# Y's product with X in six fp32r products a half: X split by ScalarE and GpSimd

## The chip, the core and the metric

One core of a Trainium2 chip runs the whole program. The metric is the device time of an execution in microseconds (us): 495.49 us is the median of three runs of the kernel before (494.56 to 497.06). Times inside an execution come from one profiled execution. The engines are TensorE (PE in the rows, its weight loads PEld), VectorE (DVE), ScalarE (ACT), GpSimd (POOL) and SyncE (SP, which issues all the DMAs here).

## The reference

Sixteen batches of two arrays of 128 channels by 1024 tokens, x and a context g, pass through two layers. Layer 0 is cross attention over channels, in both directions: the attention matrices (8 heads of 16 x 16) come from sums over all tokens, and so the layer is linear in the tokens once they are known. Layer 1 is self-contained attention of g in chunks of 64 tokens with 8 heads, added to layer 0's result; then each channel is normalised over its tokens.

```python
res_p2r = xca(heads(rgb, wq_rgb), heads(geo, wk_point), heads(geo, wv_point)) @ proj_p2r.T
res_r2p = xca(heads(geo, wq_point), heads(rgb, wk_rgb), heads(rgb, wv_rgb)) @ proj_r2p.T
x = (rgb + res_p2r) + (geo + res_r2p)              # layer 0, transposed back
out = chunk_attention(g, g, g, mask) + x           # layer 1
return (out - mean(out)) / sqrt(var(out) + 1e-5)   # over the 1024 tokens
```

## The kernel before

For each batch a small chain on matrices of 128 x 128 (names M, A, S, QA, PM) turns layer 0 into two matrices: layer 0's result is Y = WYG' G + WYX' X, with G and X the batch's g and x (128 x 1024). Y is made in two halves of 512 tokens, y0 and y1. Layer 1 makes q and k (q0, q1, k0, k1) and v (V0, V1) from G, and for each chunk and head scores, a softmax and an output; the output is normalised with a reciprocal of the sums, and WO's product (wo0, wo1) gives what is added to Y.

Products that need fp32's accuracy are made in two ways. Either TensorE multiplies fp32 operands, or both operands are split into a high part in the type fp32r and the rest, and three fp32r products are added (`product`, L753 to L757: high by high, high by rest, rest by high). Before the change Y takes three fp32r products for G and one fp32 product for X (L796). G's high part Gh is made by VectorE (`high_g`, L682), its rest Gl by GpSimd (`split_g`, L270).

The order of work is written by hand. Each engine walks the batches in its own program with a function `body(at)`; a body of batch b makes layer 1's attention of batch b and the front (M to y1, q, k, V) of batch b+1, so that the fronts of the start and of the bodies 0 to 14 make 16. Attention goes in four steps s = 0 to 3 of four chunks each, and the front's pieces lie between the steps, in the order of `PLACE`:

```python
PLACE = {0: ["M", "k0", "k1", "rb1"], 1: ["A", "q0", "S", "q1", "V0"],
         2: ["QA", "wo0", "rb0", "V1", "PM"], 3: ["y0", "wo1", "y1"]}
```

In each step TensorE makes the scores (L853), then the products for the next step's maxima (L839, L843), then a shift that subtracts the maxima from the scores (L861), then the front's pieces, then the outputs (L875) and their sums (L886). ScalarE takes the exponentials (L500) behind the shift. VectorE reduces the maxima (L653), and GpSimd spreads them over the columns for the next shift (`spread_max`, L372). Every two steps VectorE turns the sums into reciprocals (`recips`): reciprocal (L659), its high part by a cast (L661), and a combination of high part and rest (L663); TensorE broadcasts them (rb0, rb1, L895) and VectorE normalises the raw outputs with them (L670). `masked` (L577) empties wo0 and wo1 into R, GpSimd's `tail` (L379) adds Y to R.

All pieces of the front and of the tail share two banks of PSUM (misc0, misc1) in turn. A piece waits until the piece two places before it has been emptied. So V1 waits for wo0's bank, which VectorE empties into R, and y1 waits for y0's bank, which ScalarE empties (L485); VectorE's instructions run in the order of its body: in step 2 the reciprocals, the maxima of step 3, R, the normalisation, V1's bias (L644) and PM's sums (L629 to L634).

X is loaded by SyncE into one buffer as soon as the y1 before has read it. Semaphores carry every dependence; `past(engine, semaphore, at, ...)` is a wait for the count that belongs to a batch.

Of the kernel before, what the change touches and what calls it, by code (L numbers as in the profile page):

```python
# [44 lines left out]
def program(nc, x, g, xT, gT, mask, mask_ck, w_first, w_second, w_third, wo, b_v, out):  # L45
    with ExitStack() as ctx:
# [6 lines left out]
        def sem(name):  # L53
            return ctx.enter_context(nc.semaphore(name))

        G = sb("G", [C, T])
        Gh, Gl = sb("Gh", [C, 2, T], F32R), sb("Gl", [C, 2, T], F32R)
        X = sb("X", [C, T])
        XT, GT = sb("XT", [C, T]), sb("GT", [C, T])
        mrow = sb("mrow", [C, HALF])  # L60

# [32 lines left out]
        rs0 = sb("rs0", [C, 2])  # L94
        ET = sb("ET", [C, 2, C])
        QAsb = Asb
        WYG, WYX = sb("WYG", [C, C]), sb("WYX", [C, C])
        WYh, WYl = sb("WYh", [C, C], F32R), sb("WYl", [C, C], F32R)

        Y = sb("Y", [C, 2, T])  # L100
        qs = sb("qs", [C, T])
# [36 lines left out]
        maskb_in = sem("maskb_in")  # L138
        x_in, g_in, turned_in = sem("x_in"), sem("g_in"), sem("turned_in")
        g_high, g_split = sem("g_high"), sem("g_split")  # L140
        wy_high, wy_split = sem("wy_high"), sem("wy_split")
        misc_ready = [sem("misc_ready0"), sem("misc_ready1")]
        misc_out = [sem("misc_out0"), sem("misc_out1")]
# [210 lines left out]
        @block.gpsimd  # L354
        def _(pool):
            pool.memset(mrow[:], 1.0).then_inc(ones_row, 1)
            pool.memset(Vz[:, 1], 0.0).then_inc(setup_pool, 1)
            pool.memset(halfneg[:], -0.5).then_inc(setup_pool, 1)
            pool.memset(epsc[:], EPS).then_inc(setup_pool, 1)
            pool.memset(Qz0[:], 0.0).then_inc(zeroed_pool, 1)  # L360
            pool.memset(Kz1[:].bitcast(F32), 0.0).then_inc(zeroed_pool, 1)
            pool.memset(Qz1[:], 0.0).then_inc(zeroed_pool, 1)
            pool.wait_ge(setup_pool, 3)
            pool.wait_ge(setup, 3)

            def spread_max(at, s):

                n = NQ * at.par + s
                for r in range(RG):
                    past(pool, mx_taken, at, 2 * NQ, 0, 2 * s + r + 1)  # L370
                    past(pool, sc_ready, at, 2 * NQ, 0, 2 * (s - 2) + r + 1)
                    nc.gpsimd.tensor_tensor(mex[:, n % 2, r], nmx[:, n % 2, r, :, None].to_broadcast([C, 2 * HR, CH]),  # L372
                                            i2b[:, None, :].to_broadcast([C, 2 * HR, CH]), ALU.mult).then_inc(m_ready, 1)

            def tail(at, j):

                evicted(pool, at, f"wo{j}")
                r = R[:, HALF * j:HALF * j + HALF]
                nc.gpsimd.tensor_tensor(r, r, Y[:, nxt(at), HALF * j:HALF * j + HALF], ALU.add).then_inc(added, 1)  # L379

            def split_od(at, j):

                past(pool, od_high, at, 2, 0, j + 1)
                nc.gpsimd.tensor_tensor(Odl[:, j], On[:, j], as32(Odh[:, j]), ALU.subtract).then_inc(od_split, 1)  # L384

            def root(at):
                past(pool, aggr_done, at, 1, 0, 0)
                nc.gpsimd.tensor_tensor(ve[:], mv[:, 1:2], epsc[:], ALU.add).then_inc(ve_done, 1)
                past(pool, ve_done, at, 1, 0, 0)
                nc.gpsimd.tensor_tensor(rstd[:], ve[:], halfneg[:], ALU.pow).then_inc(rstd_done, 1)  # L390

            def body(at):
                if at is START:
                    spread_max(At(0, 0), 0)
                    split_g(pool, following(at), 0)
                    return
                if at is None:
                    root(before(LAST))
                    root(LAST)
                    return  # L400
                more = has_front(at)
                back = not at.first(-1)
                if more:
                    split_g(pool, at, 1)
                spread_max(at, 1)
                if not at.first(-2):
                    root(before(at))
                spread_max(at, 2)
                if back:
                    split_od(before(at), 1)  # L410
                spread_max(at, 3)
                if back:
                    tail(at, 0)
                if more:
                    spread_max(following(at), 0)
                if not is_last(at):
                    split_od(at, 0)
                if back:
                    tail(at, 1)
                if more and has_front(following(at)):  # L420
                    split_g(pool, following(at), 0)

            batches(body)

        @block.scalar
        def _(act):
# [35 lines left out]
            def front(at, name):  # L462
# [18 lines left out]
                if name in ("y0", "y1"):  # L481
# [2 lines left out]
                    past(act, added, at, 2, -1, j + 1)  # L484
                    nc.scalar.copy(Y[:, n, HALF * j:HALF * j + HALF], src[:]).then_inc(out_sem(a, name), 1)  # L485

            def raw(at, j):

                past(act, pv_done, at, NQ, 0, 2 * j + 2)
                past(act, od_split, at, 2, -1, j + 1)  # L490
                nc.scalar.copy(On[:, j], PVb[:]).then_inc(raw_out, 1)
# [11 lines left out]
            def body(at):  # L503
                if at is None:
                    raw(before(LAST), 1)
                    return
                if at is START:
                    for name in START_FRONT:
                        if name[0] == "k":
                            evict_k(at, int(name[1]))  # L510
                            narrow_k(at, int(name[1]))
                        elif name[0] == "q":
                            evict_q(at, int(name[1]))
                            narrow_q(at, int(name[1]))
                        else:
                            front(at, name)
                    return
                more, back = has_front(at), not at.first(-1)
                if back:
                    raw(before(at), 1)  # L520
                exps(at, 0, 0)
                exps(at, 0, 1)
                if more:
                    front(at, "M")
                    evict_k(at, 0)
                    evict_k(at, 1)
                if more:
                    narrow_k(at, 0)
                    narrow_k(at, 1)
                exps(at, 1, 0)  # L530
                if more:
                    front(at, "A")
                    evict_q(at, 0)
                exps(at, 1, 1)
                if more:
                    evict_q(at, 1)
                    front(at, "S")
                    narrow_q(at, 0)
                    narrow_q(at, 1)
                raw(at, 0)  # L540
                exps(at, 2, 0)
                if more:
                    front(at, "QA")
                exps(at, 2, 1)
                exps(at, 3, 0)
                exps(at, 3, 1)
                if more:
                    front(at, "y0")
                    front(at, "y1")
# [4 lines left out]
        def _(dve):  # L554
# [57 lines left out]
            def front(at, name):  # L612
# [12 lines left out]
                    nc.vector.transpose(ET[:].rearrange("p a c -> p (a c)"), E0[:].rearrange("p a c -> p (a c)")).then_inc(l0_turned, 1)  # L625
                if name == "PM":
                    src = take(dve, a, name)
                    for w, dst in enumerate((WYG, WYX)):
                        ins = nc.vector.tensor_tensor(dst[:], src[:, C * w:C * w + C], ident, ALU.add)  # L629
                    ins.then_inc(out_sem(a, name), 1)  # L630
                    evicted(dve, a, name)
                    nc.vector.tensor_copy(WYh[:], WYG[:]).then_inc(wy_high, 1)
                    past(dve, wy_high, at, 1, 1, 1)
                    nc.vector.tensor_tensor(WYl[:], WYG[:], as32(WYh[:]), ALU.subtract).then_inc(wy_split, 1)  # L634
                if name in ("V0", "V1"):
                    j = int(name[1])
                    src = take(dve, a, name)
# [112 lines left out]
        def _(pe):  # L750
            pe.wait_ge(first_in, 32)

            def product(dst, wh, wl, th, tl, stop=True):  # L753

                pe.matmul(dst[:], wh, th, start=True, stop=False)  # L755
                pe.matmul(dst[:], wh, tl, start=False, stop=False)  # L756
                return pe.matmul(dst[:], wl, th, start=False, stop=stop)  # L757

            def front(at, name):
# [29 lines left out]
                if name in ("y0", "y1"):  # L789
                    if at is START:  # L790
                        pe.wait_ge(g_split, 2)
                    past(pe, x_in, at, 16, 1, 16)
                    past(pe, wy_split, at, 1, 1, 1)
                    cols = slice(HALF * int(name[1]), HALF * int(name[1]) + HALF)
                    product(dst, WYh[:], WYl[:], Gh[:, n, cols], Gl[:, n, cols], stop=False)
                    ins = pe.matmul(dst[:], WYX[:], X[:, cols], start=False, stop=True)  # L796
                if name in ("q0", "q1", "k0", "k1"):
                    w = 0 if name[0] == "q" else 1
                    cols = slice(HALF * int(name[1]), HALF * int(name[1]) + HALF)
# [198 lines left out]
```

## Time and profile before

| what | value |
|---|---|
| median of three runs | 495.49 us (494.56 to 497.06) |
| the profiled execution's own time | 495.97 us |
| span of that profile | 494.2 us |
| TensorE, matmuls | 439.2 us busy, 89% of the span |
| VectorE | 344.0 us, 70% |
| GpSimd | 271.8 us, 55% |
| ScalarE | 242.4 us, 49% |
| mean granted clock of TensorE | 0.983 of full speed |

The busy time of an engine is the sum of its instructions' times, and an instruction that has started and is held up counts as busy. A matmul's end is modelled. The chain that ended last is followed back from the last instruction of the execution, at each step to what released it; its shares say on which engine's work the end hung. An fp32 matmul of 512 columns stands in the records as two pieces, an fp32r one as a single piece.

### The profile page before, as it was taken

To read this page: it belongs to the slowest core of one execution; us is meant where nothing else is said; L and a number is where in the kernel's file an instruction comes from. 1 tells how busy PE (TensorE), PEld (TensorE's weight loads), DVE (VectorE), ACT (ScalarE), POOL (GpSimd) and SP (SyncE) were. 2 spreads that over 40 slices of the span, in tenths; PEclk is the share of its full clock that TensorE was granted. 3 is DMA by queue.
4 is the path that set the end of the run, shared out by engine and by line. 5 is a ranking of instruction groups with operands and counts; after the bars stand their busy time and mean duration, and the time that the engine had idled before them with its cause. 6 is when DMAs were issued, how large, how long until landed. Compare 5 with 4: busy or idle time off the path is not lost.

```text
span 494.2 us, 19935 instructions
## 1 busy us (share of the span) xinstructions
PE 439.2 (89%) x8538; PEld 334.3 (68%) x8602; DVE 344.0 (70%) x637; ACT 242.4 (49%) x578; POOL 271.8 (55%) x261
## 2 busy tenths in 40 slices
PE   3779998999999999999999998999999899999881
PEld 0557777777767677777767776776777777677550
DVE  6524757686776768687676868767686876778665
ACT  1417464454736445562735456373546636364430
POOL 9033553657375465737555574745557564654651
PEclk9979999999999999999999999999999999999996
DMA  8464434544454454445445453644545364434122
GB/s 258 138 149 140 105 128 94 173 101 142 150 134 176 101 173 104 163 132 139 167 99 173 103 177 121 152 156 96 172 109 197 97 163 148 100 104 84 58 76 85
DMA packets 23096, 65.91 MB, mean 133 GB/s; under 512 B 5792, under 2 KB 6176, under 8 KB 23008
## 3 DMA queue, kind: packets, MB, share of 16 engines
q1 hardware_dynamic: 23008, 64.63, 45.6%
q8 instruction: 68, 1.11, 0.9%
q14 instruction: 20, 0.16, 0.1%
HBM read 43.63 MB, written 8.39 MB: 105 GB/s over the span
## 4 chain that ended last, share of the span: by engine, by line
PE 78%; DVE 8%; ACT 6%; issue 5%; DMA 1%; POOL 0%; SPq 0%; POOLq 0%; ACTq 0%; DVEq 0%
PE sc L853 13%; PE pv L875 7%; PE misc L808 7%; PE misc L770 6%; PE misc L796 6%; PE misc L755 6%; PE dn L886 5%; PE sc L861 5%; PE misc L757 4%; PE misc L756 4%; PE mx L843 3%; PE mx L839 3%; ACT PT L500 2%; ACT ks L454 2%; DVE nmx L653 2%
## 5 line engine op out<-in xcount | busy, mean ns | idle before, releaser
L372 POOL TENSOR_TENSOR mex<-nmx,i2b 128x512 bf16<-128x512 bf16 x128 | 131.1, 1045 | 160.9 <-DVE nmx L653 160.9
L500 ACT ACTIVATE PT<-sc,nb 128x256 f32<-128x256 f32 x256 | 103.7, 476 | 149.4 <-PE sc L861 149.4
L653 DVE TENSOR_REDUCE nmx<-mx 128x8 bf16<-128x512 f32 x128 | 82.0, 682 | 14.0 <-PE mx L843 13.8
L853 PE MATMUL sc<-Qz,ks 64*64 64x128 f32 x2048 | 70.7, 275 | 0.0
L853 PEld LDWEIGHTS sc<-Qz,ks 64*64 64x64 f32 x2048 | 55.2, 132 | 13.2 <-issue 13.2
L644 DVE TENSOR_TENSOR Vz<-misc,bv 64x512 f32<-64x512 f32 x64 | 43.5, 680 | 14.3 <-PE misc L808 13.8
L875 PEld LDWEIGHTS pv<-PT,Vz 128*32 128x32 f32 x2048 | 31.7, 109 | 20.0 <-issue 12.4
L875 PE MATMUL pv<-PT,Vz 128*32 128x64 f32 x2048 | 42.7, 222 | 2.7 <-ACT PT L500 2.7
L808 PE MATMUL misc<-first,G 128*64 128x64 f32 x1024 | 36.9, 225 | 8.9 <-DVE R L577 7.7
L379 POOL TENSOR_TENSOR R<-R,Y 128x512 f32<-128x512 f32 x30 | 43.6, 1454 | 1.7 <-DVE R L577 1.7
L808 PEld LDWEIGHTS misc<-first,G 128*64 128x64 f32 x1024 | 32.4, 138 | 17.8 <-DVE R L577 9.7
L659 DVE RECIPROCAL rc<-dn 128x128 f32<-128x128 f32 x32 | 30.6, 957 | 19.4 <-PE dn L886 18.9
L485 ACT COPY Y<-misc 128x512 f32<-128x512 f32 x32 | 18.8, 587 | 51.3 <-POOL R L379 43.2
L670 DVE TENSOR_TENSOR On<-On,misc 128x512 f32<-128x512 f32 x32 | 21.8, 680 | 27.9 <-PE misc L895 27.9
L270 POOL TENSOR_TENSOR Gl<-G,Gh 128x512 fp32r<-128x512 f32 x30 | 37.5, 1270 | 5.1 <-DVE Gh L682 5.1
L886 PE MATMUL dn<-PT,third 128*32 128x128 f32 x1024 | 39.7, 273 | 0.0
L577 DVE SCALAR_TENSOR_TENSOR R<-misc,first,maskb 128x512 f32<-128x512 f32 x30 | 22.4, 746 | 23.4 <-PE misc L757 23.4
L384 POOL TENSOR_TENSOR Odl<-On,Odh 128x512 fp32r<-128x512 f32 x30 | 38.6, 1286 | 0.0
L770 PEld LDWEIGHTS misc<-GT,XT 128*128 128x128 f32 x256 | 32.3, 198 | 3.2 <-issue 1.1
L796 PE MATMUL misc<-X,WYX 128*128 128x512 f32 x64 | 33.6, 606 | 0.0
L861 PE MATMUL sc<-mex,bones 128*128 128x512 bf16 x64 | 24.3, 379 | 10.2 <-issue 10.2
L770 PE MATMUL misc<-GT,XT 128*128 128x128 f32 x256 | 32.3, 281 | 0.0
(103 smaller groups left out, 829.2 us busy)
## 6 DMA issues: line engine op xcount, KB each, us to landing
G<-g_in SPq DMA_DIRECT2D x16, 512.0 KB, 4.2
XT<-xT_in SPq DMA_DIRECT2D x16, 512.0 KB
GT<-gT_in SPq DMA_DIRECT2D x16, 512.0 KB
X<-x_in SPq DMA_DIRECT2D x16, 512.0 KB, 4.8
Qz<-qs SPq DMA_DIRECT2D x128, 64.0 KB, 2.4
maskb<-mask_in SPq DMA_DIRECT2D x16, 512.0 KB, 4.5
y_out<-R SPq DMA_DIRECT2D x15, 512.0 KB, 2.7
Kz<-kb SPq DMA_DIRECT2D x128, 32.0 KB, 2.3
```

The lines of the kernel that those rows point to most:

```text
L372: nc.gpsimd.tensor_tensor(mex[:, n % 2, r], nmx[:, n % 2, r, :, None].to_broadcast([C, 2 * HR, CH]), i2b[:, None, :].to_broadcast([C, 2 * ...
L379: nc.gpsimd.tensor_tensor(r, r, Y[:, nxt(at), HALF * j:HALF * j + HALF], ALU.add).then_inc(added, 1)
L500: nc.scalar.activation(PT[:, n % 2, c].rearrange("p (r a) q -> p r (a q)", r=RG), SC[:, :, C * c:C * c + C], ACT.Exp, bias=col).then_inc(e ...
L644: ins = nc.vector.tensor_tensor(o, s, bias, ALU.add)
L653: nc.vector.tensor_reduce(nmx[:, n % 2, r, :], MX[r][:].rearrange("p (h k) -> p h k", k=CH), AX_X, ALU.max, negate=True).then_inc(mx_taken, 1)
L770: ins = pe.matmul(dst[:, 0:C], XT[:, C * t:C * t + C], GT[:, C * t:C * t + C], start=(t == 0), stop=(t == T // C - 1))
L796: ins = pe.matmul(dst[:], WYX[:], X[:, cols], start=False, stop=True)
L808: ins = pe.matmul(dst[CH * e:CH * e + CH, CH * t:CH * t + CH], G[:, c0:c0 + CH], WQKV[:, 2, :].rearrange("p (h e d) -> p e h d", e=2, d=D) ...
L853: pe.matmul(SC[o, r, C * c:C * c + C], ks[k, par, tokens(s, c)], slots(Qz[par][k, :, tokens(s, c)], e), start=(c == 0), stop=False, skip_g ...
L861: pe.matmul(SC[:, r], bones[:].rearrange("p c k -> p (c k)"), mex[:, n % 2, r].rearrange("p h q -> p (h q)"), start=False, stop=True, skip ...
L875: pe.matmul(PVb[32 * h:32 * h + 32, c0:c0 + CH], Vz[:, par, CQ * s + c, h].rearrange("p e d -> p (e d)"), PT[:, n % 2, c, h], start=True, ...
L886: ins = pe.matmul(DN[32 * h:32 * h + 32, 0:2 * CH], gather[:, part], PT[:, n % 2, 2 * pp:2 * pp + 2, h], start=(part == 0), stop=(part == ...
```

## The change

X gets a high part and a rest as G has them. ScalarE copies X into Xh (`high_x`, 1024 columns in one instruction), at the place behind the copy of the raw output `raw(at, 0)` and ahead of the exponentials of step 2; at the start ahead of A's eviction. GpSimd subtracts (`split_x`, two instructions of 512 columns), between `split_od` and the spread of step 3; at the start as its first work. The matrices WYG and WYX become one tile WY, summed, cast and subtracted in one VectorE instruction each. Y's halves are made by two calls of `product`, six fp32r products in all, and each half waits for its half of X's rest (`x_split`) where it waited for X's landing.

```diff
-        WYG, WYX = sb("WYG", [C, C]), sb("WYX", [C, C])
-        WYh, WYl = sb("WYh", [C, C], F32R), sb("WYl", [C, C], F32R)
+        WY = sb("WY", [C, 2, C])
+        WYh, WYl = sb("WYh", [C, 2, C], F32R), sb("WYl", [C, 2, C], F32R)
+        Xh, Xl = sb("Xh", [C, T], F32R), sb("Xl", [C, T], F32R)
...
+            def split_x(at):                                   # GpSimd
+                past(pool, x_high, at, 1, 1, 1)
+                for j in range(2):
+                    cols = slice(HALF * j, HALF * j + HALF)
+                    nc.gpsimd.tensor_tensor(Xl[:, cols], X[:, cols], as32(Xh[:, cols]), ALU.subtract).then_inc(x_split, 1)
...
                 spread_max(at, 2)
                 if back:
                     split_od(before(at), 1)
+                if more:
+                    split_x(at)
                 spread_max(at, 3)
...
+            def high_x(at):                                    # ScalarE
+                past(act, x_in, at, 16, 1, 16)
+                nc.scalar.copy(Xh[:], X[:]).then_inc(x_high, 1)
...
                 raw(at, 0)
+                if more:
+                    high_x(at)
                 exps(at, 2, 0)
...
                 if name == "PM":                               # VectorE
                     src = take(dve, a, name)
-                    for w, dst in enumerate((WYG, WYX)):
-                        ins = nc.vector.tensor_tensor(dst[:], src[:, C * w:C * w + C], ident, ALU.add)
-                    ins.then_inc(out_sem(a, name), 1)
+                    nc.vector.tensor_tensor(WY[:], src[:, 0:2 * C].rearrange("p (a c) -> p a c", a=2),
+                                            ident[:, None, :].to_broadcast([C, 2, C]), ALU.add).then_inc(out_sem(a, name), 1)
                     evicted(dve, a, name)
-                    nc.vector.tensor_copy(WYh[:], WYG[:]).then_inc(wy_high, 1)
+                    nc.vector.tensor_copy(WYh[:], WY[:]).then_inc(wy_high, 1)
                     past(dve, wy_high, at, 1, 1, 1)
-                    nc.vector.tensor_tensor(WYl[:], WYG[:], as32(WYh[:]), ALU.subtract).then_inc(wy_split, 1)
+                    nc.vector.tensor_tensor(WYl[:], WY[:], as32(WYh[:]), ALU.subtract).then_inc(wy_split, 1)
...
-                    past(pe, x_in, at, 16, 1, 16)              # TensorE, y0 and y1
+                    past(pe, x_split, at, 2, 1, int(name[1]) + 1)
                     past(pe, wy_split, at, 1, 1, 1)
                     cols = slice(HALF * int(name[1]), HALF * int(name[1]) + HALF)
-                    product(dst, WYh[:], WYl[:], Gh[:, n, cols], Gl[:, n, cols], stop=False)
-                    ins = pe.matmul(dst[:], WYX[:], X[:, cols], start=False, stop=True)
+                    product(dst, WYh[:, 0], WYl[:, 0], Gh[:, n, cols], Gl[:, n, cols], stop=False)
+                    ins = product(dst, WYh[:, 1], WYl[:, 1], Xh[:, cols], Xl[:, cols], start=False)
```

## Rows read from the trace of the kernel before

**Rows 1.** The page, part 4: the chain that ended last, by engine.
```profile
PE 78%; DVE 8%; ACT 6%; issue 5%; DMA 1%; POOL 0%; SPq 0%; POOLq 0%; ACTq 0%; DVEq 0%
```
**Rows 2.** The chain in order of time: start, us, what.
```profile
31.82 1.71 PE misc L796 x2
...
170.01 0.38 PE sc L861
170.39 0.23 PE misc L755
...
171.08 0.86 PE misc L796 x2
...
173.58 0.86 PE misc L796 x2
...
199.69 0.86 PE misc L796 x2
```
**Rows 3.** Timeline of ScalarE: start, us, line, operation, count [idle before it].
```profile
170.43 1.56 ACT L500 ACTIVATE PT<-sc,nb 128x256 f32<-128x256 f32 x4 [5.41 <-PE sc L861]
171.97 0.59 ACT L485 COPY Y<-misc 128x512 f32<-128x512 f32 x1
...
188.71 1.13 ACT L445 CAST qb<-qs 128x512 bf16<-128x512 f32 x2
189.74 0.58 ACT L491 COPY On<-pv 128x512 f32<-128x512 f32 x1
191.53 0.84 ACT L500 ACTIVATE PT<-sc,nb 128x256 f32<-128x256 f32 x2 [1.22 <-PE sc L861]
```
**Rows 4.** Timeline of GpSimd, the same period.
```profile
175.59 2.50 POOL L270 TENSOR_TENSOR Gl<-G,Gh 128x512 fp32r<-128x512 f32 x2
...
188.40 1.29 POOL L384 TENSOR_TENSOR Odl<-On,Odh 128x512 fp32r<-128x512 f32 x1
192.93 2.04 POOL L372 TENSOR_TENSOR mex<-nmx,i2b 128x512 bf16<-128x512 bf16 x2 [3.24 <-DVE nmx L653]
```
**Rows 5.** Timeline of VectorE, the same period.
```profile
168.97 0.29 DVE L634 TENSOR_TENSOR WYl<-WYG,WYh 128x128 fp32r<-128x128 f32 x1
...
176.52 0.42 DVE L661 CAST rch<-rc 128x128 fp32r<-128x128 f32 x1
176.98 1.26 DVE L663 SCALAR_TENSOR_TENSOR rcs<-rch,third,rc 128x128 fp32r<-128x128 f32 x1
...
191.64 0.23 DVE L661 CAST rch<-rc 128x128 fp32r<-128x128 f32 x1
191.90 0.35 DVE L663 SCALAR_TENSOR_TENSOR rcs<-rch,third,rc 128x128 fp32r<-128x128 f32 x1
192.17 1.28 DVE L653 TENSOR_REDUCE nmx<-mx 128x8 bf16<-128x512 f32 x2
```
**Rows 6.** Timelines of GpSimd and of VectorE at the start.
```profile
8.20 3.63 POOL L362 MEMSET Qz<- 128x4096 f32 x1
...
8.29 3.61 DVE L560 CAST indb<-first 128x128 bf16<-128x128 f32 x1
```
**Rows 7.** The chain in order of time, step 2 of the same period.
```profile
192.68 0.77 DVE nmx L653 x2
193.45 0.67 DVE R L577
...
194.17 1.15 PE misc L808 x32
```
**Rows 8.** The page, part 5: group | busy us, mean ns | idle before.
```profile
L653 DVE TENSOR_REDUCE nmx<-mx 128x8 bf16<-128x512 f32 x128 | 82.0, 682 | 14.0 <-PE mx L843 13.8
```
**Rows 9.** The page, part 6: DMA issues, KB, us to landing.
```profile
X<-x_in SPq DMA_DIRECT2D x16, 512.0 KB, 4.8
```
**Rows 10.** By stretch: busy PE, PEld, DVE, ACT, POOL; clock; DMA.
```profile
22.00:31.00 9.00, 4.31 (x62) 3.52 (x63) 4.89 (x12) 1.50 (x6) 2.04 (x2) 0.78 0.54 91
...
462.00:482.00 20.00, 15.52 (x392) 11.20 (x388) 14.39 (x27) 7.80 (x19) 10.66 (x11) 1.00 0.16 60
```

More of the change, by code:

```diff
@@ L140, in program @@
         g_high, g_split = sem("g_high"), sem("g_split")
+        x_high, x_split = sem("x_high"), sem("x_split")
         wy_high, wy_split = sem("wy_high"), sem("wy_split")
@@ L410, in body @@
                     split_od(before(at), 1)
+                if more:
+                    split_x(at)
                 spread_max(at, 3)
@@ L508, in body @@
                     for name in START_FRONT:
+                        if name == "A":
+                            high_x(at)
                         if name[0] == "k":
@@ L540, in body @@
                 raw(at, 0)
+                if more:
+                    high_x(at)
                 exps(at, 2, 0)
@@ L751, in _, with product @@
             pe.wait_ge(first_in, 32)
-            def product(dst, wh, wl, th, tl, stop=True):
-                pe.matmul(dst[:], wh, th, start=True, stop=False)
+            def product(dst, wh, wl, th, tl, start=True, stop=True):
+                pe.matmul(dst[:], wh, th, start=start, stop=False)
                 pe.matmul(dst[:], wh, tl, start=False, stop=False)
```

## The prediction

> **What bounds the kernel now.** I read the chain that ended last first [rows 1]: 78% of the span is TensorE, so what lengthens or shortens the path through TensorE moves the time nearly one for one. Then the same chain piece by piece, for one batch: Y's fp32 piece comes back every 28.61 us (171.08 and 199.69 in [rows 2]), which is the period of a batch; fifteen batch bodies issue a front half (0 to 14), and the start issues one more. Last I read the timelines of ScalarE, GpSimd and VectorE in the same period, since the change gives two of them new work. They show idle time on both: ScalarE waits 1.22 us before the exponentials of step 2, and GpSimd waits 3.24 us before the spread of step 3 [rows 3, 4]. The question is what else uses that time.
>
> **The fp32r products.** Of a half of Y the fp32 product of X is two pieces of TensorE, 0.86 us together; an fp32r product of the same shape is one piece of 0.23 us [rows 2]. Three for one: 0.69 against 0.86, 0.17 us less per half. The second half (y1) is followed by work with no other wait, so its 0.17 us counts in full. The first half (y0) does not: y1 needs y0's bank, which ScalarE empties after four exponentials. These take 1.56 us from 170.43, one each 0.36 us, so ScalarE is free at about 171.87, and the copy began at 171.97, just behind y0 [rows 3]. y0 can gain 0.10 us there and no more. So 0.27 us per batch. In batch 0 no output product stands between y0 and y1 and they lie in different banks: 0.34 us there. At the start y0's fp32 pieces ran at half clock, 1.71 us [rows 2]; three fp32r pieces at twice 0.23 take 1.38 to 1.28 (0.43 each by that row's halves); I take a saving of 0.43 there, and 0.17 for y1.
>
> **The merged sums on VectorE.** Two sums of 128 columns become one of 256, and the high and low parts are made for 256 columns. I put the low part about 0.12 us later; it ended at 169.26 [rows 5], and y0's first product, which takes 0.23 us, ended at 170.62 [rows 2], so it is ready some 0.8 us ahead and costs nothing. Without that cover it would be 0.12 us per batch.
>
> **X's high part on ScalarE.** The trace has no copy of 1024 columns there. Two casts of 512 take 1.13 us, the second 0.52 behind the first [rows 3]; so the copy takes between 1.04 and 1.13 us, and I take 1.04. It stands behind the copy of the raw output, which starts at 189.74 and holds the engine some 0.48 us: it runs from 190.22 to 191.26, and the exponentials that start at 191.53 are not delayed. X itself lands about 4.8 us after its issue [rows 9], which follows the y1 of the batch before, done at 174.44 [rows 2]: it is some eleven microseconds early. Behind this copy on ScalarE stand the exponentials, QA's scaling and nothing else until step 3; the cost on ScalarE is nothing, and up to 0.1 us if the copy takes 1.4.
>
> **X's rest on GpSimd, and what it meets.** It waits for that copy. GpSimd follows another engine by about 0.08 us (the spread of step 3 at 192.93 [rows 4] behind the first maximum, which started at 192.17 [rows 5] and takes 0.68 [rows 8]), so the two subtractions start at 191.34. The same operation on G takes 2.50 us for two [rows 4]: until 193.84, where the spread stood at 192.93. That delay itself is harmless: the spread is wanted by the shift of step 3 at 170.01 + 28.61 = 198.62 [rows 2].
>
> What is not harmless is VectorE. In the period before there is one place where G's two subtractions run on GpSimd (175.59 to 178.09, [rows 4]) while VectorE makes the high and the low part of the reciprocals. There the cast takes 0.42 us and ends at 176.94, just behind the end of GpSimd's first operation (176.86); the combination takes 1.26 us and ends at 178.24, 0.15 us behind GpSimd's second [rows 5]. Half a period later the same two operations run with GpSimd idle: 0.23 and 0.35 us, from 191.64 to 192.25 [rows 5]. Another sign of the same thing is the start: a memset on GpSimd lasts from 8.20 to 11.83, and a cast on VectorE issued at 8.29 ends at 11.90 [rows 6]. So these operations of VectorE wait until GpSimd's running operation ends. In the page's sums this is hidden, as the waiting counts as busy time.
>
> The new subtractions start at 191.34, 0.30 us ahead of the cast at 191.64. By the pattern of 175.59 (2.65 us from GpSimd's start to the end of the combination) the combination ends at 193.99 and not at 192.25: 1.74 us late. Behind it on VectorE, in order, are the two maxima of step 3, the masked output R and the normalisation; the chain of [rows 7] goes through exactly these: maxima 192.68 (part that counts), R 193.45, then V1 on TensorE at 194.17, which needs R's bank. TensorE itself waits for the combination too (the broadcast rb0). So V1 starts 1.74 us later, and everything behind it in the batch with it; nothing behind it has slack that gives this back, as each wait there is on TensorE's own work. Bounds for this term: 0 (VectorE comes first both times; a later start of GpSimd gains nothing either) and 2.02 us (subtractions of 1.29 us like the one at 188.40 [rows 4], and the combination's 0.35 in full behind the second: 194.27). I take 1.74, from the nearest rows, which show the very same pair of operations.
>
> The Trainium skill, SBUF — State Buffer, section Who interferes with whom, states that GpSimd and VectorE share one pair of ports as an exclusive lock, that a copy or an operation with two inputs in SBUF takes it, and that whoever issues first keeps it for the whole instruction while the other fully blocks. By that rule the combination's whole 0.35 us would begin only at 193.84 and be done at 194.19: a delay of 1.94 us, and 520.0 for the time. The rows show the blocked operation ending 0.08 to 0.15 us behind GpSimd's, so I stay with the rows.
>
> **The start.** X's copy stands ahead of A's on ScalarE and X's rest ahead of the first spread. I count 0.15 us for A's late eviction (between 0 and 1.0, the copy's length; V1 waits for VectorE meanwhile).
>
> **The sum.** Batches 1 to 14: 14 x (1.74 - 0.27) = 20.6. Batch 0: 1.74 - 0.34 = 1.4. Start: 0.15 - 0.43 - 0.17 = -0.45. Together 21.5 us on the profiled execution's 495.97: 517.5. That execution lies 0.48 above the median of 495.49, so against the median: 517.0.
>
> **Rivals.**
> - One block instead of two (10%). If the copy on ScalarE ends 0.3 to 0.9 us later than worked out, the cast at 191.64 passes first, GpSimd's first subtraction starts at 191.87, and the combination waits for that one alone: 191.87 + 1.27 + 0.15 = 193.29, 1.04 us late. 14 x 0.77 + 0.70 - 0.45 = 11.0: 506.5. For it: no row shows a copy of 1024 columns on ScalarE. Against it: even two whole casts (1.13 us) leave 0.2 us.
> - No block, and the kernel is faster (14%). If GpSimd begins only after 192.25, or gives way to VectorE, the products' gain stands alone: 14 x 0.27 + 0.34 + 0.45 = 4.6 us less, 490.9. It decides where X's copy ends: it would need to end after 192.17, so last 1.95 us or start 0.9 us later, and the spread of step 3 would then begin at 194.8 and still end 1.8 us before the shift. For it: GpSimd stands idle 3.24 us there, and the gain in TensorE's pieces is plain. Against it: the waits of [rows 5].
> - The clock drops (6%). The new idle stretches of TensorE (1.3 us ahead of rb0, 1.2 ahead of V1) could lower the granted clock; in the start it was 0.78 in a stretch with TensorE 48% busy (4.31 of 9.00 us, [rows 10]). If V1 alone, the 1.15 us behind the wait [rows 7], then runs at half speed, that is 17 us more over 15 batches: 534. Against it: in the last batch, where TensorE waits for ScalarE in every step and is busy 15.52 of 20.00 us, it stayed at 1.00 [rows 10].
>
> **How the numbers follow.** Two blocks 70%, and its own range is 513 to 521: the delay between 1.6 and 2.02 us moves it by 2 down and 4 up over the batches, the gain of the products between 0.17 and 0.34 by 1.5 either way. One block 10%, none 14%, clock 6%. The range 504 to 523 takes in the first two; 20% is left out. 0.5% (2.5 us) is about what a measurement can tell from no change. Slower by more: 0.70 + 0.10 + 0.06 = 0.86. Of the 14% without a block 0.12 is faster by over 0.5%, and 0.02 ends within it, if the gain of y0 is lost as well.
>
> **What would show it.** In the profile after: the combination takes about 1.26 us in both places of a batch, and the cast of the second place about 1.05 (from 191.64 to just behind 192.61); V1's wait for R or for the combination's broadcast grows by about 1.7 us; GpSimd's subtractions of X start 0.2 to 0.4 us before the cast; Y's X pieces take 0.23 us each. The period would be 28.61 + 1.47 = 30.1 us. It is wrong if the combination of the second place stays at 0.35, if the copy on ScalarE ends after the cast's start, or if the period is 28.6 or less.

## The result and the profile after

The changed kernel takes 543.51 us (median of 6 runs, 541.38 to 545.98) against 494.82 for the kernel before on the same chips: a ratio of 1.097 (95% interval 1.093 to 1.101). That is 48.7 us slower; 517.0 with a range up to 523 was forecast. The sign and the delay on VectorE came as forecast, and a second loss, somewhat larger, came on top of it.

The page of the changed kernel, parts 1, 2 and 4: span, busy time, the granted clock in 40 slices (tenths of full speed), and the chain by engine.

```profile
span 544.2 us, 20095 instructions
PE 471.8 (87%) x8634; PEld 364.1 (67%) x8634; DVE 378.3 (70%) x621; ACT 256.2 (47%) x594; POOL 312.3 (57%) x293
PEclk9979898989889898988989799897999989799996
PE 61%; DVE 17%; ACT 12%; issue 8%; DMA 1%; DVEq 0%; POOL 0%; SPq 0%; ACTq 0%; POOLq 0%
```

Two things stand out. VectorE's share of the chain, 8% in [rows 1], is 17%. And the clock row is full of eights and sevens in the middle of the kernel; its mean is 0.923, where it was 0.983.

Step 2 of one batch shows the first loss. The timeline of all engines, weight loads left out: start, us, engine, line, operation, [idle before it <- what ended that].

```profile
205.51 1.05 ACT L502 CAST Xh<-X 128x1024 fp32r<-128x1024 f32 x1
...
206.63 2.51 POOL L393 TENSOR_TENSOR Xl<-X,Xh 128x512 fp32r<-128x512 f32 x2 [1.65 <-PE sc L881]
...
206.93 1.06 DVE L681 CAST rch<-rc 128x128 fp32r<-128x128 f32 x1
...
208.03 1.25 DVE L683 SCALAR_TENSOR_TENSOR rcs<-rch,third,rc 128x128 fp32r<-128x128 f32 x1
...
209.43 0.63 PE L915 MATMUL misc<-rcs,scatter 128*128 128x128 f32 x4 [1.50 <-DVE rcs L683]
...
211.20 1.97 PE L828 MATMUL misc<-first,G 128*64 128x64 f32 x32 [1.13 <-DVE R L598]
```

X's copy takes 1.05 us, and GpSimd's two subtractions wait for it, though their row names TensorE's shift. They start 0.07 us behind the copy's end (206.56) and 0.30 us before VectorE's cast; the cast takes 1.06 and the combination 1.25 us, against 0.23 and 0.35 in [rows 5]. From the start of the cast to the end of the combination it is 2.35 us (206.93 to 209.28); in [rows 5] it was 0.61 (191.64 to 192.25). The delay is 1.74 us. TensorE waits 1.50 us for it ahead of rb0 and 1.13 for R ahead of V1. In the kernel before these two waits were 0.31 and 0.56 us, so they grew by 1.76 together:

```profile
192.94 0.66 PE L895 MATMUL misc<-rcs,scatter 128*128 128x128 f32 x4 [0.31 <-ACT Asb L479]
...
194.17 1.15 PE L808 MATMUL misc<-first,G 128*64 128x64 f32 x32 [0.56 <-DVE R L577]
```

V1 then takes 1.97 us, where it took 1.15.

That last figure is the second loss. Stretches around the same step: length, busy time of PE, PEld, DVE, ACT, POOL, then granted clock and DMA.

```profile
203.00:207.00 4.00, 4.00 (x133) 3.41 (x129) 2.79 (x7) 3.73 (x10) 2.35 (x3) 1.00 0.30 74
207.00:211.20 4.20, 1.57 (x11) 0.98 (x9) 4.17 (x6) 1.91 (x6) 3.37 (x4) 0.96 0.56 89
211.20:214.30 3.10, 3.10 (x40) 2.76 (x43) 1.60 (x3) 0.00 (x0) 2.03 (x2) 0.50 0.51 85
214.30:217.40 3.10, 3.10 (x104) 2.56 (x104) 2.34 (x6) 0.01 (x1) 0.00 (x0) 1.00 0.45 163
```

TensorE, with 1.57 us of work in 4.20, comes out of the wait at a granted clock of 0.50, that is 1.2 GHz and not 2.4. How long this lasts differs between batches; the chain, in order of time, shows a short case and the next batch's long one.

```profile
211.20 1.97 PE misc L828 x32
213.17 0.73 PE misc L807 x2
213.90 0.43 PE misc L808 x2
214.32 0.58 PE pv L895 x32
...
242.60 1.98 PE misc L828 x32
244.58 0.73 PE misc L807 x2
245.31 0.43 PE misc L808 x2
245.73 1.01 PE pv L895 x32
246.74 0.85 PE dn L906 x16
247.60 1.44 PE sc L873 x32
```

In the first, V1 (1.97 for 1.15) and PM (0.73 and 0.43 for 0.42 and 0.22) cost 1.34 us more than before; in the second, outputs, sums and scores are slow as well (1.01, 0.85, 1.44 for 0.58, 0.44, 1.03), 2.60 in all. The period, from one M to the next (L790), follows: M starts at 192.78, 224.18 and 256.83 on the chain, 31.40 and then 32.65 us apart. Over the batches 1 to 14 it is 31.40 to 33.28, where delay and gain alone give 28.61 + 1.74 - 0.27 = 30.08.

### The profile page after: what moved, and what is told of

Same layout as the page of the kernel before. It is cut to its first block, busy times and chain, and to the rows that moved or that the text cites. A ratio compares the mean times of both kernels' runs of the same rounds, so it can differ in the third digit from the quotient of the medians.

```text
span 544.2 us, 20095 instructions
## 1 busy us (share of the span) xinstructions
PE 471.8 (87%) x8634; PEld 364.1 (67%) x8634; DVE 378.3 (70%) x621; ACT 256.2 (47%) x594; POOL 312.3 (57%) x293
## 4 chain that ended last, share of the span: by engine, by line
PE 61%; DVE 17%; ACT 12%; issue 8%; DMA 1%; DVEq 0%; POOL 0%; SPq 0%; ACTq 0%; POOLq 0%
PE sc L873 10%; PE pv L895 6%; PE misc L790 5%; PE misc L828 5%; PE sc L881 5%; PE misc L775 5%; PE dn L906 5%; ACT PT L517 5%; PE misc L777 4%; PE misc L776 4%; DVE Vz L664 3%; DVE rch L681 3%; DVE rc L679 3%; DVE nmx L673 2%; PE misc L807 2%
## 5 line engine op out<-in xcount | busy, mean ns | idle before, releaser
L393 POOL TENSOR_TENSOR Xl<-X,Xh 128x512 fp32r<-128x512 f32 x32 | 40.0, 1273 | 39.0 <-ACT Xh L502 24.1
L828 PE MATMUL misc<-first,G 128*64 128x64 f32 x1024 | 45.8, 256 | 16.2 <-DVE R L598 15.8
L828 PEld LDWEIGHTS misc<-first,G 128*64 128x64 f32 x1024 | 40.7, 166 | 25.0 <-DVE R L598 17.8
L895 PE MATMUL pv<-PT,Vz 128*32 128x64 f32 x2048 | 48.1, 240 | 2.8 <-ACT PT L517 2.8
L895 PEld LDWEIGHTS pv<-PT,Vz 128*32 128x32 f32 x2048 | 36.2, 121 | 15.7 <-issue 9.8
L906 PE MATMUL dn<-PT,third 128*32 128x128 f32 x1024 | 43.9, 294 | 0.0
L915 PE MATMUL misc<-rcs,scatter 128*128 128x128 f32 x128 | 20.6, 283 | 24.9 <-DVE rcs L683 23.9
L915 PEld LDWEIGHTS misc<-rcs,scatter 128*128 128x128 f32 x128 | 16.8, 190 | 37.9 <-issue 29.2
L881 PE MATMUL sc<-mex,bones 128*128 128x512 bf16 x128 | 38.7, 384 | 0.6 <-issue 0.6
L683 DVE SCALAR_TENSOR_TENSOR rcs<-rch,third,rc 128x128 fp32r<-128x128 f32 x32 | 37.4, 1169 | 1.1
```

Of the source, the lines that this page charges most:

```text
L393: nc.gpsimd.tensor_tensor(Xl[:, cols], X[:, cols], as32(Xh[:, cols]), ALU.subtract).then_inc(x_split, 1)
L828: ins = pe.matmul(dst[CH * e:CH * e + CH, CH * t:CH * t + CH], G[:, c0:c0 + CH], WQKV[:, 2, :].rearrange("p (h e d) -> p e h d", e=2, d=D) ...
L881: pe.matmul(SC[:, r], bones[:].rearrange("p c k -> p (c k)"), mex[:, n % 2, r].rearrange("p h q -> p (h q)"), start=False, stop=True, skip ...
L895: pe.matmul(PVb[32 * h:32 * h + 32, c0:c0 + CH], Vz[:, par, CQ * s + c, h].rearrange("p e d -> p (e d)"), PT[:, n % 2, c, h], start=True, ...
L906: ins = pe.matmul(DN[32 * h:32 * h + 32, 0:2 * CH], gather[:, part], PT[:, n % 2, 2 * pp:2 * pp + 2, h], start=(part == 0), stop=(part == ...
```

## The experiments

Theory A: GpSimd's subtractions hold up VectorE's cast and combination (called the lock in the expectations); TensorE waits for these; the wait lowers its clock. Rival B: the fp32r products lower the clock. Rival C: the wait of y0 and y1 for X's parts, or GpSimd's additional 2.5 us as such, costs the time. The medians of before beside these runs lie between 494.85 and 495.99 us.

### Products alone

```diff
                 raw(at, 0)
-                if more:
-                    high_x(at)
...
                     split_od(before(at), 1)
-                if more:
-                    split_x(at)
```

> The six products stay; X is split only once, in the start, and the bodies of batches 0 to 14 use that first X's parts, so from the second batch on Y is made from the wrong X. No work for X on ScalarE and GpSimd in the bodies. Theory A (GpSimd's subtractions hold up VectorE's cast and combination, TensorE then stands idle and its clock falls): period 28.61 - 0.27 = 28.34 us, granted clock 0.98 as before, 490 to 492 us. Rival B (the six fp32r products themselves lower the clock): clock near 0.92, 515 us or more. Rival C (the wait of y0 and y1 for X's parts costs the time): 490 to 492 as well, so B alone falls by this run.

In this kernel y0 and y1 of the bodies wait for X's landing again and not for its rest.

Measured: 489.61 us, ratio 0.988 (0.986 to 0.990), clock 0.985. The chain in order of time has M at an even distance, at 231.00 and 259.34 for instance. The period is the expected 28.34 us: the products are worth 0.27 us a batch, and B falls.

### The split alone

```diff
-                    ins = product(dst, WYh[:, 1], WYl[:, 1], Xh[:, cols], Xl[:, cols], start=False)
+                    ins = pe.matmul(dst[:], WY[:, 1], X[:, cols], start=False, stop=True)
```

> The split of X stays on ScalarE and GpSimd and y0 and y1 wait for it, but X's product is made in fp32 again; X's parts are not used. Theory A: the whole loss and none of the gain: 545 to 552 us, clock about 0.92, the combination 1.25 us in both places of a batch. Rival B: the time of before, 495, plus at most 26 for the lock with the clock at 0.98: 521.

Measured: 550.07 us, ratio 1.108 (1.107 to 1.110), clock 0.923. The loss is all in the split: with the fp32 product back, the kernel is 6.6 us slower than the changed one, which is about the 6.4 us that the fp32r products saved in the run before.

### TensorE kept at work while it waits

```diff
+                filled = j == 0 and has_front(body_at)
+                for _ in range(6 if filled else 0):
+                    pe.matmul(dst[:], scatter[:, 0], scatter[:].rearrange("p n m -> p (n m)"), start=True, stop=True, ...)
                 past(pe, rc_split, at, 2, 0, j + 1)
-                for part in range(4):
+                for part in [0, 1, 2, 3] * (3 if filled else 1):
```

> The changed kernel, with TensorE kept at work while it waits in step 2: six extra products on constants ahead of the wait for the combination, into the bank that rb0 overwrites, and rb0's own four products made three times. Theory A in two parts (delay by the lock 1.74 us per batch, and the clock as a second loss): the delay stays, the clock goes back to about 0.98, the period is 30.1 us and the time 514 to 520. If the clock's fall has nothing to do with TensorE's idle time: 543 and clock 0.92. If the delay itself comes from something on TensorE: more than 545.

Measured: 517.25 us, ratio 1.043 (1.042 to 1.045), clock 0.986. TensorE's timeline in step 2 of one batch:

```profile
199.57 1.63 PE L915 MATMUL misc<-scatter 128*128 128x512 f32 x6 [0.30 <-ACT Asb L491]
201.04 1.45 PE L919 MATMUL misc<-rcs,scatter 128*128 128x128 f32 x12
202.54 1.15 PE L828 MATMUL misc<-first,G 128*64 128x64 f32 x32
```

V1 is back at 1.15 us. M follows M at 184.10, 214.19, 244.26 and 274.37 on the chain, a period of 30.1. This kernel does more on TensorE than the changed one and is 26 us faster. The two losses are thereby told apart: the delay by GpSimd, less the products' gain, takes 495.99 to 517.25, and the clock's fall takes that to 543.51 (measured beside 494.82 for the kernel before), 1.75 us per batch in 15 batches.

### One idle stretch filled at a time

The same edit with the six extra products alone, or with rb0's repeats alone.

> The changed kernel with only the first idle stretch of TensorE filled, by six extra products ahead of rb0; the 1.1 us ahead of V1 stay idle. The lock's delay is 1.74 us per batch as before. If one idle stretch is enough to lower the clock: 530 to 545 and clock near 0.92. If it takes both: 517 and 0.98.

> The changed kernel with only the second idle stretch filled, by making rb0's four products three times; the 1.5 us ahead of rb0 stay idle. If one idle stretch is enough to lower the clock: 530 to 545 and clock near 0.92. If it takes both: 517 and 0.98.

Measured: with the first stretch filled 518.18 us, ratio 1.044 (1.042 to 1.047), clock 0.983; with the second filled 530.55, ratio 1.069 (1.065 to 1.072), clock 0.955. With the first filled the 0.92 us ahead of V1 stay idle and V1 takes 1.15:

```profile
201.49 1.15 PE L828 MATMUL misc<-first,G 128*64 128x64 f32 x32 [0.92 <-DVE R L598]
```

With the second filled the clock falls in about every other batch, as the chain's M shows (191.35, 221.42, 252.78 and 282.85, so 30.07, 31.36 and 30.07 us apart). TensorE's timeline of a batch in which it falls:

```profile
238.07 1.61 PE L919 MATMUL misc<-rcs,scatter 128*128 128x128 f32 x12 [1.49 <-DVE rcs L683]
239.84 1.98 PE L828 MATMUL misc<-first,G 128*64 128x64 f32 x32 [0.15 <-DVE R L598]
```

So neither of the two expectations holds for both runs: the idle 0.92 us ahead of V1 did not lower the clock alone, the 1.49 us ahead of rb0 did it in about half of the batches, and both together, in the changed kernel, in every batch. Why one batch falls and the next doesn't is not settled.

### The subtractions behind the spread

```diff
-                if more:
-                    split_x(at)
                 spread_max(at, 3)
+                if more:
+                    split_x(at)
```

> The changed kernel with GpSimd's two subtractions of X behind the spread of step 3, not ahead of it. They then start some 0.8 us after VectorE's combination has ended. Theory A: the combination of step 2 takes 0.35 us again, V1 starts as early as before, clock 0.98. The tail's addition on GpSimd then ends some 2.5 us later and meets VectorE's parts of WY: y0 may wait up to 0.3 us, so 490 to 497 us. Rival C (the loss comes from GpSimd's extra 2.5 us or from the wait of y0 for X's parts): 515 or more, as both are as large and later.

Measured: 496.76 us, ratio 1.002 (1.001 to 1.003), clock 0.981. In step 2 cast and combination are short. GpSimd's row of one batch, with the tail's addition behind the subtractions:

```profile
223.68 2.51 POOL L393 TENSOR_TENSOR Xl<-X,Xh 128x512 fp32r<-128x512 f32 x2
226.15 1.31 POOL L381 TENSOR_TENSOR R<-R,Y 128x512 f32<-128x512 f32 x1
```

and VectorE's, where the rest of WY is held up by that addition:

```profile
226.37 1.37 DVE L654 TENSOR_TENSOR WYl<-WY,WYh 128x256 fp32r<-128x256 f32 x1
```

It ends at 227.74, and y0 starts at 227.89, 0.53 us behind the start of the shift ahead of it; in the filled kernel that distance was 0.03 (206.99 to 207.02). The period is 28.66 us, so the products' gain is given back. The row fits the same mechanism at another place, and in the last kernel below, where the addition ends before it (222.77), the rest of WY starts at 222.96 and takes 0.43 us. C falls: all of GpSimd's added work and y0's wait are still there, and 46.8 us of the loss are not.

### One subtraction ahead of the spread, one behind

```diff
-                    split_x(at)
+                    split_x(at, 0)
                 spread_max(at, 3)
+                if more:
+                    split_x(at, 1)
```

> GpSimd's first subtraction stays where the change put it, the second stands behind the spread of step 3. Theory A: the cast waits for the one subtraction (about 1.0 us instead of 0.23), the combination runs at 0.35: V1 0.8 us late instead of 1.74. Without a fall of the clock 501 to 504; TensorE then stands idle for some 0.4 and 1.3 us in step 2, and if that lowers its clock as well, up to 525. Rival C: as the change, 540 or more.

Measured: 522.46 us, ratio 1.053 (1.050 to 1.056), clock 0.943. VectorE's rows in step 2:

```profile
200.14 1.06 DVE L683 CAST rch<-rc 128x128 fp32r<-128x128 f32 x1
201.24 0.35 DVE L685 SCALAR_TENSOR_TENSOR rcs<-rch,third,rc 128x128 fp32r<-128x128 f32 x1
```

One subtraction, one operation held up: the delay is 0.83 us. TensorE is idle for 0.59 and 1.13 us in that step, and the clock falls here too, to a mean of 0.70 in the 3.5 us behind it (203.50 to 207.00). But it does not fall in every batch. On the chain M starts at 339.60, 370.27, 399.46, 428.63 and 459.30: two of these periods are 29.19 and 29.17 us, which is what delay and gain alone give (28.61 + 0.83 - 0.27), and the other eleven of the thirteen are 30.67 to 30.73. In one of the two, TensorE is busy for 1.77 of the 3.50 us ahead of V1 and the clock stays at 1.00 behind it (417.00 to 420.50); in the batch above it was busy for 1.79 of 3.51. With almost the same waits and work it fell once and once it didn't, and what decides between the two is open.

### The same, with TensorE kept at work

Three extra products ahead of rb0, rb0's products three times.

> The kernel with one subtraction ahead of the spread and one behind it, with TensorE kept at work in step 2: three extra products ahead of rb0, rb0's four products three times. Theory A: the lock's 0.83 us stay, the clock returns to about 0.98: period 29.17 us, 501 to 505. If the 522 of that kernel had another cause than the clock: 515 or more.

Measured: 507.25 us, ratio 1.024 (1.022 to 1.027), clock 0.983. The period is 29.3 us, 0.13 above the expected 29.17: V1 starts at 197.56, while R's bank was free at 197.39, so the repeats of rb0 ran over. That is 2 us over 15 batches and accounts for the time above the expected 501 to 505. The 15 us between this kernel and the one before it are the clock's.

### Memsets in place of the subtractions

```diff
+        spare = sb("spare", [C, 2, 1408])
...
-                    nc.gpsimd.tensor_tensor(Xl[:, cols], X[:, cols], as32(Xh[:, cols]), ALU.subtract).then_inc(x_split, 1)
+                    if at is START:
+                        ins = nc.gpsimd.tensor_tensor(Xl[:, cols], X[:, cols], as32(Xh[:, cols]), ALU.subtract)
+                    else:
+                        ins = nc.gpsimd.memset(spare[:, j], 0.0)
+                    ins.then_inc(x_split, 1)
```

> The changed kernel with GpSimd's two subtractions in the bodies replaced, at the same place and behind the same wait, by two memsets of 1408 columns into a spare tile, about 1.26 us each by the memsets of the start; X's rest is that of the start's X throughout, so Y is made with the wrong rest. What of GpSimd's work holds VectorE up? If any running operation of GpSimd does: the cast near 1.05 and the combination near 1.25 us as in the changed kernel, 541 to 546. If the cast is held by any operation and the combination, with its two inputs in SBUF, only by one that reads SBUF: cast near 1.05, combination 0.35 in step 2, as with one block: 503 to 524. If only reading counts: both short, 490 to 493.

Measured: 527.95 us, ratio 1.065 (1.063 to 1.068), clock 0.934. The timelines of GpSimd and VectorE in step 2:

```profile
201.44 2.56 POOL L397 MEMSET spare<- 128x1408 f32 x2 [1.62 <-PE sc L886]
...
201.76 1.03 DVE L686 CAST rch<-rc 128x128 fp32r<-128x128 f32 x1
202.83 0.35 DVE L688 SCALAR_TENSOR_TENSOR rcs<-rch,third,rc 128x128 fp32r<-128x128 f32 x1
```

The memsets run from 201.44 to 204.00. The cast waits for the first of them; the combination runs in the middle of the second at its undisturbed 0.35 us. So what holds VectorE up depends on both instructions: the cast is held by either kind of GpSimd work, the combination only by the subtraction.

This is the row of 7 of the 15 batches. In the other 8 the two memsets follow each other in 2.48 us, not 2.56, and the cast is held by both, for 2.23 to 2.24 us; the chain has such a case:

```profile
482.64 2.25 DVE rch L686
```

In these 8 batches TensorE waits 1.77 us ahead of rb0, more than in the changed kernel, and V1 is some 2.0 us late. The expectation had only the case with one memset, and that is where the 4 us above its range come from, together with the clock: a run at a mean clock of 0.947 took 527.35 us, while a run of the kernel with one subtraction took 520.23 at 0.946, so the clock alone does not explain them. Why the cast gets in between the memsets in some batches and not in others is not settled; between the two subtractions of the changed kernel it got in in every batch (1.04 to 1.07 us).

### X's copy earlier, the subtractions in two free places

```diff
                     narrow_k(at, 0)
                     narrow_k(at, 1)
+                    high_x(at)
                 exps(at, 1, 0)
...
                 raw(at, 0)
-                if more:
-                    high_x(at)
...
-                    split_x(at)
+                    split_x(at, 0)
                 spread_max(at, 3)
+                if more:
+                    split_x(at, 1)
```

> X's copy on ScalarE moves up into step 1, behind the casts of k, where ScalarE waits for the exponentials; GpSimd's first subtraction of X stands behind split_od and can start some 1.9 us before VectorE's cast, so that it ends before the cast starts; the second stands behind the spread of step 3, and the tail's addition ends 1.25 us sooner than in the run with both behind it. Theory A: cast and combination of step 2 at 0.23 and 0.35 us, no late part of WY, clock 0.98, period 28.34 us: 489 to 492, about 0.99 of before. Rival C (the wait for X's parts or GpSimd's added 2.5 us cost the time): 495 or more.

Measured: 490.40 us, ratio 0.989 (0.987 to 0.991), clock 0.983. It beats both kernels, the one before by 1.1%. GpSimd's rows:

```profile
214.97 1.28 POOL L393 TENSOR_TENSOR Xl<-X,Xh 128x512 fp32r<-128x512 f32 x1
...
220.26 1.28 POOL L393 TENSOR_TENSOR Xl<-X,Xh 128x512 fp32r<-128x512 f32 x1
```

and VectorE's:

```profile
216.97 0.23 DVE L682 CAST rch<-rc 128x128 fp32r<-128x128 f32 x1
217.24 0.35 DVE L684 SCALAR_TENSOR_TENSOR rcs<-rch,third,rc 128x128 fp32r<-128x128 f32 x1
```

The first subtraction ends at 216.25, 0.72 us before the cast; the second starts when step 2's reciprocals are done. The work that GpSimd and ScalarE do is the changed kernel's to the instruction. From 543.51 to 490.40 us is a matter of place alone.

## Why the prediction was wrong in size, step by step

- **The products:** right. 0.27 us per batch, with y0's gain limited by ScalarE's exponentials, was measured as 28.61 to 28.34 in the period. At the start the first half's X pieces take 1.28 us where they took 1.71, the 0.43 that was put down.
- **X's copy on ScalarE:** right, 1.05 us for 1.04.
- **GpSimd's start before VectorE's cast:** right, 0.30 us ahead.
- **The delay:** right, 1.74 us; the combination's end lies 2.65 us behind GpSimd's start, as in the one place of [rows 4, 5] where the pair had met before. With TensorE's clock kept up the sum comes out: 517.25 us for 517.0. What carries this is the period, 30.1 us as forecast. That the total is as close is partly luck: by M on the chain that kernel's start is 1.76 us shorter than before, where 0.45 was put down, and its first batch 2.21 longer, where it was 1.4.
- **The clock:** this is the step that failed. The likeliest case took TensorE's speed behind the wait as unchanged; the sum has no term for it, and the fall stood as a rival with 6% and a price of 17 us on top of the delay (534). It happened in every batch, at 26 us. Two errors lie in it. Of the two stretches in [rows 10], the one with the clock at 1.00 was taken as the nearer, with 15.52 us of work in 20.00; step 2 of the changed kernel has 1.57 us in 4.20, and the other stretch, 4.31 in 9.00 with 0.78, was the nearer. This was a reason for a higher chance and not for certainty, as the kernel with one subtraction shows. And the price was that of V1 alone, while PM and in the long cases outputs, sums and scores were slow too: by the periods 1.3 to 3.2 us per batch, not 1.15.
- **The range**, 504 to 523, left out the clock's case above it and the one without a block below it. A loss that may follow from the likeliest case's own idle time belongs in that case, not beside it.
- The rule of the Trainium skill (SBUF — State Buffer, Who interferes with whom), read so that the blocked instruction begins only when the other ends, would have made the delay 1.94 us; 1.74 was measured.

## What to carry to other kernels

An idle stretch on an engine is not free for work when a neighbour runs there: before moving work to GpSimd, look at which VectorE instructions lie under it, and whether the path that sets the end goes through them; the clash shows in VectorE's rows as longer durations (1.06 us for 0.23, 1.25 for 0.35), not as a wait. A delay on TensorE's path can cost twice, once as the wait and once at TensorE's lower clock behind it, so both are to be priced. And where such a clash is the loss, move the work and keep it: the same instructions in two other gaps turned 543.51 us into 490.40.

## What the runs showed of the hardware

TensorE's granted clock fell to 0.50 behind idle stretches of 1.50 and 1.13 us with rb0 between them, out of a stretch at 1.00. It did not fall when extra products with no use filled both stretches, or the first alone, and that made a kernel with more work 25 to 26 us faster. Behind stretches of 0.59 and 1.13 us it fell in most batches and stayed at 1.00 in some, in the same execution.

VectorE's cast is held up by a memset of GpSimd as by a subtraction (1.03 and 1.06 us for 0.23), and in 8 of 15 batches by two memsets in a row (2.23 to 2.24). The combination with two inputs in SBUF is held by the subtraction alone (1.25, but 0.35 under a memset). The Trainium skill, SBUF — State Buffer, section Who interferes with whom, states this of the combination: an instruction of VectorE with two inputs in SBUF contends with a GpSimd instruction that reads SBUF, not with one that only writes it. The combination's two times, 1.25 and 0.35 us, agree with it.
